# A pass over 64 graphs in three stages: the loads at its begin, the coefficient band between stages 1 and 2, unread products and one bias product

**Profile.** One profiled execution on the slowest core, in us unless ns is written; L12 is line 12 of the kernel. 1 busy time (PEld: TensorE's weight loads), 2 busy tenths in 40 slices (PEclk: granted clock), 3 DMA queues, 4 the chain that ended last, 5 costly groups with the idle time before them and its releaser, 6 DMA issues. The chain is left out here.

```text
span 785.6 us, 19469 instructions
## 1 busy us (share of the span) xinstructions
PE 713.2 (91%) x4770; PEld 614.1 (78%) x4770; DVE 657.4 (84%) x3043; ACT 470.6 (60%) x1464; POOL 245.3 (31%) x565
## 2 busy tenths in 40 slices
PE   2899999999998888898888999998889999999997
PEld 1689888988887777777777787877778788888884
DVE  3899999999956887888888888888887577788866
ACT  1689999999974443444444444434443476666664
POOL 3455566665534410020001100000000365555542
PEclk9999999999999999999999999999995899999999
DMA  8423322332234774333334432333321223333323
GB/s 219 140 86 97 105 85 83 91 87 83 82 26 125 127 112 121 109 83 96 94 97 127 113 89 86 105 86 103 102 62 45 76 62 91 106 107 109 108 68 95
DMA packets 117830, 76.40 MB, mean 97 GB/s; under 512 B 28984, under 2 KB 108348, under 8 KB 117348
## 3 DMA queue, kind: packets, MB, share of 16 engines
q1 hardware_dynamic: 116280, 73.79, 34.4%
q0 software_dynamic: 1440, 1.38, 1.4%
HBM read 53.78 MB, written 21.33 MB: 96 GB/s over the span
## 5 line engine op out<-in xcount | busy, mean ns | idle before, releaser
L1106 PE MATMUL bank<-xh,w_t 128*128 128x128 f32 (+1 forms) x642 | 135.2, 298 | 4.7
L723 ACT ACTIVATE rg<-bank,bias 128x64 f32<-128x64 f32 x128 | 40.3, 315 | 153.4 <-PE bank L1106 153.4
L1106 PEld LDWEIGHTS bank<-xh,w_t 128*128 128x128 f32 x642 | 98.6, 197 | 21.8 <-DVE xh L991 20.9
L629 POOL TENSOR_TENSOR rs<-mv,epsc 128x2 f32<-128x2 f32 x96 | 19.5, 203 | 234.0 <-DVE mv L1045 233.7
L1106 PE MATMUL bank<-terms,w_t 128*128 128x64 f32 x254 | 56.0, 303 | 28.3 <-DVE terms L984 27.3
L1106 PEld LDWEIGHTS bank<-terms,w_t 128*128 128x128 f32 x254 | 39.3, 195 | 49.6 <-DVE terms L984 49.0
L596 POOL DMA_DIRECT2D bdiag<-an_scr x36 | 22.0, 617 | 173.8 <-DVE xh L1017 157.6
L632 POOL TENSOR_TENSOR rs<-rs,mhalf 128x2 f32<-128x2 f32 x96 | 71.5, 744 | 7.5
L1005 DVE TENSOR_TENSOR wide<-first,xh 128x384 f32<-128x384 f32 (+3 forms) x126 | 65.4, 519 | 4.6 <-DVE xh L991 0.3
L744 ACT ACTIVATE hc<-bank,bias 128x64 f32<-128x64 f32 x128 | 40.2, 314 | 46.6 <-PE bank L1106 44.1
L1106 PE MATMUL bank<-w_s,w_t 128*128 128x128 f32 x384 | 59.9, 292 | 6.6 <-DVE w_s L920 5.0
(11 more groups left out here) (144 smaller groups left out, 2140.0 us busy)
## 6 DMA issues: line engine op xcount, KB each, us to landing
first<-c_scr SPq DMA_DIRECT2D x15, 320.0 KB, 3.5
first<-c_scr SPq DMA_DIRECT2D x15, 288.0 KB, 4.1
first<-in_adj_dram SPq DMA_DIRECT2D x64, 64.0 KB, 1.8
at_scr<-slots SPq DMA_DIRECT2D x64, 64.0 KB, 1.6
ae_scr<-slots SPq DMA_DIRECT2D x64, 64.0 KB, 1.7
an_scr<-first SPq DMA_DIRECT2D x64, 64.0 KB, 1.7
bdiag<-ae_scr SPq DMA_DIRECT2D x32, 128.0 KB, 2.2
bdiag<-at_scr SPq DMA_DIRECT2D x32, 128.0 KB, 2.4
```

What stands on the lines that cost most here:

```text
L629: g.tensor_tensor(rs[:, :, 0:1], mv[:, :, 1:2], epsc[:, 0:2].rearrange("p (a b) -> p a b", b=1), ALU.add).then_inc(q_ve[i], 1)
L723: a.activation(rg[:, :], bR[:, col:col + T], ACT.Sigmoid, bias=bias[:, 2:3]).then_inc(s_r2, 1)
L1106: return mm(out_, l, r, start=start, stop=True, skip_group_check=True)
```

**Old kernel.**

| what | value |
|---|---|
| time, median of 3 runs | 787.04 us (786.72 to 792.23) |
| the profiled execution: time, span | 787.38 us, 785.6 us |
| busy share of TensorE, VectorE, ScalarE, GpSimd | 91%, 84%, 60%, 31% |
| 30 to 100 us: busy PE, DVE, ACT | 66.36, 67.55, 63.84 us of 70 |
| 580 to 590 us: PE records, granted clock | 53, 1.00 |
| 590 to 600, 600 to 610 us: PE records, granted clock | 40 at 0.56, 44 at 0.50 |
| 660 to 700 us (stage 3): PE busy | 40.00 us of 40 |

**Task.**

```python
def step(W, inp):                                    # layer 0, scan over graphs
    x, A = inp
    score = x @ pool_p / p_norm
    vals, idx = jax.lax.top_k(score, k)
    x_hat = x[idx] * jnp.tanh(vals)[:, None]
    W_new = gru_cell(W[-1], x_hat)[None]
    return (W_new, A @ (x @ W_new[-1]))
...
def step(h, i):                                      # layer 1, scan over nodes
    x = jnp.take(h_e, i, axis=1)
    x_par = jnp.einsum('bj,bjd->bd', jnp.take(norm_adjT, i, axis=1), h)
    r, z = jnp.split(x @ W_ioux.T + b_ioux + x_par @ W_iouh.T + b_iouh, 2, axis=1)
    r, z = (jax.nn.sigmoid(r), jax.nn.sigmoid(z))
    hc = jnp.tanh(x @ W_coux.T + b_coux + x_par * r @ W_couh.T + b_couh)
    return jax.lax.dynamic_update_slice(h, (z * x_par + (1.0 - z) * hc)[:, None, :], (0, i, 0)), None
...
h = jax.nn.relu(((1.0 + eps) * x + adj @ x) @ W1 + b1)     # layer 2
return h @ W2 + b2
...
h = layer_norm(x, ln_gamma, ln_beta)                 # layer 3
return x + jax.nn.relu((adj @ h) @ W_rel + b_rel + h @ W_root)
```

**Patch.**

- x comes in groups: graphs 0 and 1 first, then 2 and 3, then four at a time, issued in the course of the pipeline. The pool vector and the three weights of layer 0 are issued by ScalarE, the latter when graphs 0 and 1 have landed. Biases and the other weights are issued by SyncE in its rounds 4 and 5.
- The weights of layer 0 are turned in TensorE's round 4, the others with the biases in round 7; copies, bias sums and the norm of the pool vector move into the pipelines. VectorE clears the 5120 columns of `bdiag` that GpSimd cleared, and GpSimd the 6144 of VectorE.
- The band is loaded in eight pieces of eight graphs, each when its graphs have been stored. Its turning goes from lag 13 to lag 10 and its copy into VectorE's round of the same number.
- In the drain, the last turned states alternate between two banks, and four unread products a round become two. At node 0 of stage 2 ten become six.
- The bias b2 was added per graph as a product of a row of ones with one row of b2, 128 columns wide; now it is added per pair as a product of the identity with b2 in all rows, 256 columns wide.

The diff, cut to its core:

```diff
+        LAST_TURNS = T - 4
+        def turn_bank(t):
+            return bN if t >= LAST_TURNS and t % 2 == 0 else bW
...
-            sp.dma_start(x_res[:, 0:PRO, :], x[0:PRO, :, :].rearrange("t n d -> n t d")).then_inc(s_xload[0], 16)
...
-            for i, name in ((W_IH, "L0_gnn_W_ih"), (W_HH, "L0_gnn_W_hh"), (W_IX, "L1_gnn_W_ioux"),
-                            (W_IH1, "L1_gnn_W_iouh"), (W_CX, "L1_gnn_W_coux"), (W_CH, "L1_gnn_W_couh")):
-                c = d[name].shape[0] // P
-                w(w_nat[:, i:i + c, :], d[name].rearrange("(c p) k -> p c k", p=P))
-            w(w_nat[:, W_0, :], d["L0_gnn_W0"].rearrange("a p k -> (a p) k"))
-            w(p_bc[:, :], d["L0_gnn_pool_p"].partition_broadcast(P))
...
-                w(b_nat[c0:c0 + c, :], d[name].rearrange("(c p) -> c p", p=P))
-                c0 += c
...
-            def load_rest(t, q, u, w):
-                if isinstance(t, int) and PRO + t * UN < T:
-                    some = slice(PRO + t * UN, PRO + (t + 1) * UN)
-                    sp.dma_start(x_res[:, some, :], x[some, :, :].rearrange("t n d -> n t d")).then_inc(s_xload[1], 16)
-                if isinstance(t, int) and t == PRO - 1:
+            def load_four(c):
+                some = slice(c * UN, (c + 1) * UN)
+                sp.dma_start(x_res[:, some, :], x[some, :, :].rearrange("t n d -> n t d")).then_inc(s_xload[c % 3], 16)
+            def load_x4(t, q, u, w):
+                if t == 1:
+                    sp.dma_start(x_res[:, 2:UN, :], x[2:UN, :, :].rearrange("t n d -> n t d")).then_inc(s_xload[0], 16)
+                    load_four(1)
+                if t % UN == 3 and t // UN + 2 < T // UN:
+                    load_four(t // UN + 2)
+                if t == LATE:
                     load_late()
+            def load_biases(t, q, u, w):
+                if t != 0:
+                    return
+                c0 = 0
+                for name in ("L0_gnn_b_ih", "L0_gnn_b_hh", "L1_gnn_b_ioux", "L1_gnn_b_iouh", "L1_gnn_b_coux",
+                             "L1_gnn_b_couh", "L2_gnn_b1", "L3_gnn_ln_gamma", "L3_gnn_ln_beta"):
+                    c = d[name].shape[0] // P
+                    sp.dma_start(b_nat[c0:c0 + c, :], d[name].rearrange("(c p) -> c p", p=P)).then_inc(s_bload, 16)
...
+            def load_weights2(t, q, u, w):
+                if t != 0:
+                    return
+                for i, name in ((W_IX, "L1_gnn_W_ioux"), (W_IH1, "L1_gnn_W_iouh"), (W_CX, "L1_gnn_W_coux"),
+                                (W_CH, "L1_gnn_W_couh")):
+                    c = d[name].shape[0] // P
+                    sp.dma_start(w_nat[:, i:i + c, :], d[name].rearrange("(c p) k -> p c k", p=P)).then_inc(s_wload[1], 16)
             def load_late():
...
-            pipeline(sp, T, [(6, store_at), (2, load_adj), (0, load_rest), (6, store_adjn)])
-            for u in range(UN):
-                sp.wait_ge(s_anout[u], 16 * (T // UN))
-            band = bass.AP(an_scr.tensor, 1, [[N * N, T], [N + 1, N - 1], [1, BAND]])
-            sp.wait_ge(s_wt_sb, 5)
-            sp.dma_start(coef[:, 0:(N - 1) * BAND].rearrange("b (n i) -> b n i", i=BAND), band).then_inc(s_cts, 16)
+            def load_band(t, q, u, w):
+                if t not in BAND_LAST:
+                    return
+                t0 = t + 1 - BLK
+                sp.wait_ge(s_wt_sb, WT_COPIES)
+                for i in range(UN):
+                    sp.wait_ge(s_anout[i], 16 * ((t + 1) // UN))
+                band = bass.AP(an_scr.tensor, t0 * N * N + 1, [[N * N, t + 1 - t0], [N + 1, N - 1], [1, BAND]])
+                sp.dma_start(coef[t0:t + 1, 0:(N - 1) * BAND].rearrange("b (n i) -> b n i", i=BAND), band).then_inc(s_band, 16)
+            sp.dma_start(x_res[:, 0:2, :], x[0:2, :, :].rearrange("t n d -> n t d")).then_inc(s_xfirst, 16)
+            pipeline(sp, T, [(6, store_at), (2, load_adj), (2, load_x4), (6, store_adjn), (4, load_biases), (5, load_weights2), (8, load_band)])
...
-            g.memset(ones[:, :], 1.0).then_inc(s_const, 1)
-            g.memset(bdiag[:, 0:near_cols], 0.0).then_inc(cleared, 1)
...
+            g.memset(bdiag[:, CLEARED:], 0.0).then_inc(cleared, 1)
...
-            for c in range(4):
-                n = min(4, 13 - 4 * c)
-                act.wait_ge(s_wt_ps, c + 1)
-                a.activation(w_t[:, 4 * c:4 * c + n, :], banks[c][:, 0:n * P], ACT.Copy).then_inc(s_wt_sb, 1)
...
-            a.activation(w_s[:, 0, :], w_t[:, W_0, :], ACT.Copy).then_inc(w_ready, 1)
-            act.wait_ge(s_setp, 3)
-            act.wait_ge(s_rpn, 1)
+            def weights(dst, name, done):
+                a.dma_start(dst, d[name].rearrange("(c p) k -> p c k", p=P)).then_inc(done, 16)
...
+            a.dma_start(p_bc[:, :], d["L0_gnn_pool_p"].partition_broadcast(P)).then_inc(s_pload, 16)
+            act.wait_ge(s_xfirst, 16)
+            weights(w_nat[:, W_IH:W_IH + 3, :], "L0_gnn_W_ih", s_wload[0])
+            weights(w_nat[:, W_HH:W_HH + 3, :], "L0_gnn_W_hh", s_wload[0])
+            a.dma_start(w_nat[:, W_0, :], d["L0_gnn_W0"].rearrange("a p k -> (a p) k")).then_inc(s_wload[0], 16)
...
+            def copy_weights1(t, q, u, w):
...
+                act.wait_ge(s_wt_ps, 1)
+                a.activation(w_t[:, 0:4, :], bR[:, 0:4 * P], ACT.Copy).then_inc(s_wt_sb, 1)
+                act.wait_ge(s_wt_ps, 2)
+                a.activation(w_t[:, 4:7, :], bZ[:, 0:3 * P], ACT.Copy).then_inc(s_wt_sb, 1)
+                act.wait_ge(s_wt_sb, 2)
+                a.activation(w_s[:, 0, :], w_t[:, W_0, :], ACT.Copy).then_inc(w_ready, 1)
...
+            def copy_weights2(t, q, u, w):
...
+                act.wait_ge(s_wt_ps, 4)
+                a.activation(bcol[:, :], bO[:, 2 * P:2 * P + 16], ACT.Copy).then_inc(s_wt_sb, 1)
+                a.activation(w_t[:, 11:13, :], bO[:, 0:2 * P], ACT.Copy).then_inc(s_wt_sb, 1)
+                a.activation(w_t[:, 7:11, :], bW[:, 0:4 * P], ACT.Copy).then_inc(s_wt_sb, 1)
             def sig_r(t, q, u, w):
+                if t == 0:
+                    act.wait_ge(s_setp, 3)
...
             pipeline(act, T, [(8, sig_r), (4, copy_at), (8, sig_z), (5, tanh_score), (13, relu_b), (8, tanh_n), (9, copy_wn),
-                              (4, relu_a), (6, copy_xa), (14, copy_ht)])
+                              (4, relu_a), (6, copy_xa), (14, copy_ht), (5, copy_weights1), (7, copy_weights2)])
...
-            v.memset(bdiag[:, near_cols:near_cols + 3 * far_cols], 0.0).then_inc(cleared, 1)
-            dve.wait_ge(s_wload, 16 * NW)
...
-            dve.wait_ge(s_wt_sb, 5)
...
+            v.memset(bdiag[:, 0:CLEARED], 0.0).then_inc(cleared, 1)
...
+            def biases(t, q, u, w):
...
+                dve.wait_ge(s_wt_sb, 3)
...
+            dve.wait_ge(s_const, 7)
...
             def stats_a(t, q, u, w):
-                if isinstance(t, int):
-                    dve.wait_ge(s_xload[t >= PRO], 16 if t < PRO else 16 * X_LOADS)
-                elif not xload[0]:
-                    dve.wait_ge(s_xload[1], 16 * X_LOADS)
+                if t < 2:
+                    dve.wait_ge(s_xfirst, 16)
+                else:
+                    dve.wait_ge(s_xload[q % 3], 16 * (q // 3 + 1))
...
                 spread_of(lambda t, u: at(x_res, t), st_b, stB)(t, q, u, w)
+            def copy_coef(t, q, u, w):
+                if t != T - 1:
+                    return
+                dve.wait_ge(s_ctp, 1)
+                v.tensor_copy(cf_turned[:, 0:8, :], bAT[:, :].rearrange("p (c b) -> p c b", b=T))
+                v.tensor_copy(cf_turned[:, 8:CHUNKS, :], bSB[:, 0:(CHUNKS - 8) * T].rearrange("p (c b) -> p c b", b=T)).then_inc(
+                    s_cts, 1)
...
-            pe.wait_ge(s_wload, 16 * NW)
-            pe.wait_ge(s_const, 8)
-            for i in range(13):
-                ins = turn(banks[i // 4][:, (i % 4) * P:(i % 4 + 1) * P], w_nat[:, i, :], ident[:, :])
-                if i % 4 == 3:
-                    ins.then_inc(s_wt_ps, 1)
-            turn(banks[3][:, P:P + 16], b_nat[:, :], ident[0:16, 0:16]).then_inc(s_wt_ps, 1)
-            pe.wait_ge(s_wt_sb, 5)
+            pe.wait_ge(s_const, 7)
+            def turn_weights1(t, q, u, w):
+                if t != 0:
+                    return
+                pe.wait_ge(s_wload[0], 16 * 3)
+                for i in range(7):
+                    ins = turn((bR, bZ)[i // 4][:, i % 4 * P:(i % 4 + 1) * P], w_nat[:, i, :], ident[:, :])
+                    if i in (3, 6):
+                        ins.then_inc(s_wt_ps, 1)
+            def turn_weights2(t, q, u, w):
+                if t != 0:
...
+                pe.wait_ge(s_wload[1], 16 * 4)
+                for i in range(7, 13):
+                    j = (i - 7) % 4
+                    ins = turn((bW, bO)[(i - 7) // 4][:, j * P:(j + 1) * P], w_nat[:, i, :], ident[:, :])
+                    if i == 10:
+                        ins.then_inc(s_wt_ps, 1)
+                pe.wait_ge(s_bload, 16 * NB)
```

(121 more changed lines are left out.)

**Estimate beforehand.** Weight loads queued behind x were taken to bound the start, the coefficient band the boundary between stages 1 and 2, TensorE stage 3. Terms of -9, -4 and -2.5 us sum to -15.5, giving 771.5 us, between 765 and 780.

**Effect.** Change in run time: -4.7%.

| | before | changed |
|---|---|---|
| time, median | 786.88 us (4 runs, 784.28 to 792.23) | 750.54 us (4 runs, 749.92 to 751.24) |
| span of the profiled execution | 785.6 us | 748.1 us |

The ratio is 0.953, 95% interval 0.948 to 0.958. The prediction was 771.5 us, in 765 to 780: the kernel became faster, by more than twice the forecast. The two profiled executions lie 37.5 us apart, the medians 36.3.

The account below looks back on a forecast made before the run.

Parts of the forecast that it names:

- stage 3 is bound by TensorE: Stage 3: TensorE is full and the chain runs through it, so cheaper bias products shorten the time.
- The step that failed: Stage 3, bias products: one record for 256 columns replaces two a graph, saving 40 ns a graph; term -2.5 us.
- The start: Before the first gate products: first statistics end near 6.5 us, 11 us earlier; less 2 us taken back, term -9 us.
- The 2 us taken back: Start: deducted from the 11 us because weight turns and their copies now lie inside the first rounds.
- The boundary between stages 1 and 2: Coefficient band turned three rounds earlier, near 229.3 us; its chain then ends near 237.2 instead of 241.37; term -4 us.
- The states' chain: Between stages 1 and 2: with fewer unread products, ready about when the coefficient chain ends, near 237.2 us.
- The feared slowdown by the clock: Stage 2: granted clock falls to 0.50 over 120 us, costing 25 us, giving 796.5 us; chance of slower 0.03.

**Why the prediction was wrong.**

**The main cause of the gain was mis-sized tenfold.** It is the b2 product of stage 3, which ran over one row of the array between products over 128. Stage 3 became 24.5 us shorter (167.2 to 142.8 us), where 2.5 us were forecast. That stage 3 is bound by TensorE was right, and that the product's columns stay was right too. The step that failed: "The columns stay, only the cost of a separate product goes, for which I estimate 40 ns a graph". It put what a one-row product costs beyond its columns at a small sum for which no row stood. A separate product does cost little: with the identity over 128 rows but still one product of 128 columns per graph, stage 3 took 144.0 us, so joining the two gives 1.3 us, 20 ns a graph. The term left out is the change of rows, 23.2 us. At the way in and at the way out TensorE's weight load no longer starts ahead of its product, and the starts in the trace are about 0.4 us further apart in all; 64 graphs paid it 64 times. With the one-row product alone put back into the changed kernel, it took 777.0 us and stage 3 167.2; with the new product alone in the kernel before, 766.3 us against 790.7 and stage 3 142.9. With two one-row products directly behind each other stage 3 took 154.9 us, so each change is paid for, not each product. Over 64 rows it took 167.3, so it isn't the single row either. Products over 80 and over 116 rows in stage 2, between products over 128, show no such gap.

The Trainium skill, TensorEngine Tiling (Array Packing), Key Properties, says that changing the tiling mode, unlike changing the tile, drains TensorE, and its list of configurations has modes of 64 and of 32 rows. The traces fit it: 1 and 64 rows pay, 80 and 116 rows, which are more than such a mode has, don't. That a plain product over few rows counts as a mode of its own is my reading. The traces give the price that the page doesn't: about 0.4 us for a way in and out among float32 products of 128 columns. The Trainium skill, TensorE: Matmul & The Clock Gate, Why this matters for your kernels, says that a single product over 32 rows takes as long as one over 128. No run has 32 rows. With one row it holds for the second of two such products, 0.22 us as for a full one, but it isn't the price of one that stands alone among full ones.

**It could be read before.** The forecast took from a group of rows that a bias product has two records; their mean duration, 321 ns, is little above the 278 of the two-record `bdiag` products next to them. These durations overlap and don't show the distance. The starts in the timeline of stage 3 do: 681.20, 681.52, 681.93 us around the old product, where the same two records of a full product take 0.22 us.

**The start was right.** Forecast were 9 us, measured 9.2. The first statistics began at 6.17 us (forecast 6.5), bound by VectorE's own clearing, and not by x any more: ScalarE, which also waits for graphs 0 and 1, issues its first weight load at 5.44. The 2 us taken back for turning the weights inside the first rounds came out as 12.28 - 9.96 = 2.3 us. In the five other executions with the new start the first gate product came still earlier, at 16.85 to 18.20 us against 18.45. No run took the start apart: that it is the loads' order that brings it is read from the two timelines.

**The boundary between stages 1 and 2 was right, in size and in cause.** Forecast were 4 us for turning the band three rounds earlier, measured 3.97. With the band back in its old place and the shorter drain kept, the way from layer 0's last product to the first use of a coefficient took 12.7 us, against 12.9 before and 8.8 changed; the drain alone gives 0.2 us. The states' chain was, as foreseen, ready just before: VectorE waits another 1.12 us for the coefficients. What the shorter drain gives once the band is early, by my estimate about 1 of the 4 us, no run shows.

**The feared slowdown by the clock stayed away.** The way to a slower kernel was that fewer unread products let the granted clock fall through early stage 2, at a cost of 25 us. The changed kernel has two short falls there, 0.66 in 245 to 250 us and 0.66 in 290 to 300 us; the kernel before has one, 0.83 in 300 to 310 us. The mean over stage 2 is 0.96 in both, and stage 2 took 377.1 us against 377.0. That they agree so closely is luck: with only the b2 product altered, stage 2 took from 373.9 to 379.8 us in four runs.

The sum: 9.20 + 3.97 - 0.13 + 24.46 = 37.50 us, the difference of the two spans.

**What to carry to other kernels.**

In a stretch that TensorE bounds, look for products over few rows (1 and 64 here) among products over 128, such as a bias added from one row of ones: fill them up to 128 rows (an identity with the bias in all rows does it), or put them directly behind each other. Judge a product by the distance from its start to the next start, not by the mean duration of its group. Before you cut products that only keep the clock up, see whether the wait that they cover goes too: with the band late and the drain short, TensorE waited 2.52 us and the granted clock fell to 0.50 behind it, though no cost of that could be told from the spread of the runs.

**What the runs showed of the hardware that I had not expected.**

- A product over one row and one over 64 rows cost the same between full ones: stage 3 took 167.20 and 167.34 us, against 144.02 with 128 rows. The surcharge is about 0.4 us for both changes together, and a second short product behind the first has none (0.63 - 0.41 = 0.22 us). Products over 80 and 116 rows have none either (0.50 us for four records over 116 rows, 0.50 for four over 128).
- In these stretches a weight load starts 0.11 us ahead of its product behind a full product of 128 columns, and together with it at either change between 128 rows and 1 or 64.
- A wait of 2.52 us of TensorE was followed by a granted clock of 0.50, in 235 to 240 us, in which it left 25 records instead of 33. A long wait isn't needed for it: with the two one-row products behind each other the clock was 0.50 from 244 to 248 us, and TensorE had not waited over 0.51 us at once since 227.
